# Two layers of attention and experts on one core: projection weights loaded during the first attention, its products in another order, denominators counted by TensorE alone

### Which function is being tuned?

```python
# first layer, attention
q, k, v = split(h @ Wqkv.T)
attn = softmax((q @ k.T) / sqrt(32))
ctx = attn @ v
x = x + ga * (ctx @ Wproj.T + bproj)
# first layer, experts
h = layernorm(x) * (1 + cb) + sb
probs = softmax(h @ gate_w)
top_p, top_i = top_k(probs, 2)
out = sum over the two experts of top_p * (gelu(h @ w1[e] + b1[e]) @ w2[e] + b2[e] + gelu(h @ wd[e]) @ wu[e])
out = out + 0.2 * (gelu(h @ sw1 + sb1) @ sw2 + sb2 + gelu(h @ swd) @ swu)
x = x + gb * out
```

### What does the change do?

The first batch's V is held in the buffer that later takes `wproj`, and `wproj` is loaded when the 13th group has been weighed. GpSimd's sums go away; `count` is made for each of the four tiles of `prob`, directly behind its `weigh`. The order of products within a group is another, and so is the place of ScalarE's copies. In the next stage the projections, the transposes of x for the first region and the router's passes are interleaved otherwise, and the norm steps of batches 2 and 3 move to other steps of the first region. The signatures of the two functions take `wproj`, and `load_v` writes to `v[b]`.

```diff
@@ -490,21 +490,23 @@
     loaded, v_loaded = [k.sem(f"a0_stack_loaded{i}") for i in range(RING)], [k.sem(f"a0_v_loaded{b}") for b in range(B)]
-    x_loaded = k.sem("x_loaded")
+    x_loaded, w_loaded = k.sem("x_loaded"), k.sem("a0_wproj_loaded")
     consts, zero_ready, zero_stored = k.sem("a0_consts"), k.sem("zero_ready"), k.sem("zero_stored")
...
     st_full, p_ready = k.sem("a0_st_full"), k.sem("a0_p_ready")
-    weighed, summed, den_part = k.sem("a0_weighed"), k.sem("a0_summed"), k.sem("a0_den_part")
+    weighed, den_part = k.sem("a0_weighed"), k.sem("a0_den_part")
     ctx_taken, den_taken, recip_done, ctx_done = (
...
         stacks = k.sb("a0_stacks", [P, RING, 2, 4, S], F32R, stack=st)
-        v = k.sb("a0_v", [P, B, TB, D], stack=st)
+
+        v_rest = k.sb("a0_v", [P, B - 1, TB, D], stack=st)
+        v = [wproj] + [v_rest[:, b, :, :] for b in range(B - 1)]
         ones, zeros = k.sb("a0_ones", [P, HN], stack=st), k.sb("zero_rows", [P, 1, D], stack=st)
         mx, neg = k.sb("a0_max", [P, 16], stack=st), k.sb("a0_neg_max", [16, P], F32R, stack=st)
-        prob, sums = k.sb("a0_prob", [P, TB, 4, S], stack=st), k.sb("a0_prob_sums", [P, 2, 4, S], stack=st)
+        prob = k.sb("a0_prob", [P, TB, 4, S], stack=st)
         ctx_raw, den_raw = k.sb("a0_ctx_raw", [P, 2, S], stack=st), k.sb("a0_den_raw", [P, 2, S], stack=st)
@@ -557,7 +559,10 @@
                         load_stacks(g + RING)
+                sp.wait_ge(weighed, TB * ((QUADS - 1) * B + 1))
+                sp.dma_start(wproj[:, :, :], ins["wproj"]).then_inc(w_loaded, 16)
                 sp.wait_ge(x_loaded, 16 * B)
+                sp.wait_ge(w_loaded, 16)
@@ -568,13 +573,7 @@
                 for g in range(GROUPS):
-                    for p in range(2):
-                        for a in range(4):
-                            pool.wait_ge(p_ready, 16 * g + 8 * p + a + 5)
-                            if g > 0:
-                                pool.wait_ge(den_part, 2 * g + p - 1)
-                            pool.tensor_tensor(sums[:, p, a, :], prob[:, 2 * p, a, :], prob[:, 2 * p + 1, a, :],
-                                               ALU.add).then_inc(summed, 1)
+                    pool.wait_ge(p_ready, 16 * g + 16)
@@ -618,17 +617,17 @@
                         col = g // B * P + HN * a
-                        mm = pe.matmul(ctx[HN * a:HN * (a + 1), :], v[:, g % B, t, col:col + HN], prob[:, t, a, :],
+                        mm = pe.matmul(ctx[HN * a:HN * (a + 1), :], v[g % B][:, t, col:col + HN], prob[:, t, a, :],
                                        start=(t == 0), stop=(t == TB - 1))
...
-                def count(g, p):
-                    pe.wait_ge(summed, 8 * g + 4 * p + 4)
-                    if p == 0 and g > 0:
+                def count(g, t):
+
+                    if t == 0 and g > 0:
                         pe.wait_ge(den_taken, g)
                     for a in range(4):
-                        mm = pe.matmul(den[HN * a:HN * (a + 1), :], ones[:, :], sums[:, p, a, :],
-                                       start=(p == 0), stop=(p == 1))
+                        mm = pe.matmul(den[HN * a:HN * (a + 1), :], ones[:, :], prob[:, t, a, :],
+                                       start=(t == 0), stop=(t == TB - 1))
                     mm.then_inc(den_part, 1)
@@ -640,41 +639,43 @@
-                    for s in range(5):
+                    for s in range(4):
                         ahead(s)
+                    for s in range(4):
                         score_t(g, s)
+                    ahead(4)
                     ahead(5)
+                    score_t(g, 4)
+                    ahead(6)
+                    ahead(7)
+                    score_t(g, 5)
                     weigh(g, 0)
-                    ahead(6)
-                    score_t(g, 5)
-                    ahead(7)
-                    score_t(g, 6)
+                    count(g, 0)
                     ahead(8)
-                    score_t(g, 7)
-                    if g > 0:
-                        count(g - 1, 1)
                     ahead(9)
-                    score_t(g, 8)
+                    for s in (6, 7, 8):
+                        score_t(g, s)
                     ahead(10)
-                    weigh(g, 1)
                     ahead(11)
                     score_t(g, 9)
+                    weigh(g, 1)
+                    count(g, 1)
                     ahead(12)
-                    score_t(g, 10)
                     ahead(13)
-                    score_t(g, 11)
+                    for s in (10, 11):
+                        score_t(g, s)
                     ahead(14)
+                    ahead(15)
+                    for s in (12, 13):
+                        score_t(g, s)
                     weigh(g, 2)
-                    ahead(15)
-                    score_t(g, 12)
+                    count(g, 2)
+                    score_t(g, 14)
                     if g + 1 < GROUPS:
                         turn_max(g + 1)
-                    score_t(g, 13)
-                    count(g, 0)
-                    score_t(g, 14)
                     score_t(g, 15)
                     weigh(g, 3)
-                count(GROUPS - 1, 1)
+                    count(g, 3)
@@ -691,7 +692,7 @@
                 def take_den(g):
-                    act.wait_ge(den_part, 2 * g + 2)
+                    act.wait_ge(den_part, 4 * g + 4)
                     act.copy(den_raw[:, g % 2, :], den[:, :]).then_inc(den_taken, 1)
@@ -699,24 +700,20 @@
-                        act.wait_ge(weighed, 4 * g + t - 3)
-                        act.wait_ge(summed, 8 * g - 7 + 4 * (t // 2) + a)
+                        act.wait_ge(den_part, 4 * g + t - 3)
                     act.activation(prob[:, t, a, :], scT[:, n % 2, :], ACT.Exp, scale=NORM).then_inc(p_ready, 1)
...
                         take_ctx(g - 1)
-                    for s in range(9):
-                        weights(g, s)
                     if g > 0:
                         take_den(g - 1)
-                    for s in range(9, 13):
+                    for s in range(15):
                         weights(g, s)
...
                         negate(g + 1)
-                    for s in range(13, 16):
-                        weights(g, s)
+                    weights(g, 15)
                 take_ctx(GROUPS - 1)
@@ -1159,7 +1156,7 @@
         assert NT == FC
-        wproj, bias = sb("wproj", [P, KC, D]), sb("bproj", [P, D])
+        bias = sb("bproj", [P, D])
         x_raw, y_sb = late[:, 0:5, :], late[:, 5:10, :]
@@ -1289,7 +1286,6 @@
-                sp.dma_start(wproj[:, :, :], ins["wproj"]).then_inc(proj_loaded, 16)
                 sp.dma_start(bias[:, :], ins["bproj"].broadcast_to([P, D])).then_inc(proj_loaded, 16)
@@ -1322,7 +1318,7 @@
                     for c in range(FC):
-                        if isinstance(v, int) and v == 0 and c == 1:
+                        if isinstance(v, int) and v == 0 and c == 4:
                             norm.scale(pool, B - 1)
@@ -1357,7 +1353,7 @@
                         if first:
-                            pe.wait_ge(router.t_taken, 2 * TB)
+                            pe.wait_ge(router.t_taken, TB)
                     elif c in (None, 1):
@@ -1430,13 +1426,13 @@
-                            router.tensor(pe, 2)
                             for a in range(2, STEPS - 1):
...
                                 output(a - 1, (a - 1) % 2, used)
-                                if a == 5:
+                                if a == 2:
+                                    router.tensor(pe, 2)
+                                if a == 7:
                                     router.tensor(pe, 3)
-                            count()
                             return last_steps(used)
@@ -1450,6 +1446,8 @@
                         hidden(STEPS - 1, 0, used)
+                        if isinstance(v, int) and v == 0:
+                            count()
                         if not after:
@@ -1479,17 +1477,20 @@
-                pe.wait_ge(proj_loaded, 32)
                 for n in range(10):
...
                 router.tensor(pe, 0)
-                for n in range(10, 14):
+                for n in (10, 11):
                     project(n // TB, n % TB)
+                for c in (0, 1):
+                    turn(0, 4, c, first=True)
+                for n in range(12, NT):
+                    project(n // TB, n % TB)
+                for c in (2, 3):
+                    turn(0, 4, c, first=True)
+
+                pe.wait_ge(xt_split, KC)
                 router.tensor(pe, 1)
-                for n in range(14, NT):
-                    project(n // TB, n % TB)
-                for c in range(KC):
-                    turn(0, 4, c, first=True)
                 loops(pe, body)
@@ -1533,12 +1534,14 @@
                                 step(c // 8, c % 8, used)
-                                if c == 0:
+                                if c == 1:
```

(62 more changed lines are left out.)

### What does the profiler show before the change?

The page is one execution under the profiler, slowest core; times in us unless marked ns, Lnnn a source line. Parts: engine busy times, 40 slices in busy tenths (PEclk is TensorE's granted clock), DMA queues, the critical chain, the costliest instruction groups (busy, mean ns, idle before and its releaser), DMA issues. The chain is left out here.

```text
span 2690.9 us, 30802 instructions
## 1 busy us (share of the span) xinstructions
PE 2273.4 (84%) x10163; PEld 1633.3 (61%) x10164; DVE 1174.8 (44%) x1882; ACT 746.6 (28%) x1282; POOL 738.9 (27%) x616
## 2 busy tenths in 40 slices
PE   6995888877899999999999999999656770999980
PEld 4672333335777878989878888887524440566640
DVE  3333777645464444343444434444257752111114
ACT  4222555512222223222232322222212220212211
POOL 0002666534122622111222112122244414000016
PEclk8996999987999999999999999999877775999995
DMA  6538476241233643131331322213242217411215
GB/s 250 204 142 234 134 213 183 63 153 52 97 128 117 245 166 114 63 118 49 135 135 62 135 94 104 104 62 145 78 156 86 88 41 252 172 65 62 67 63 186
DMA packets 105384, 337.72 MB, mean 126 GB/s; under 512 B 10176, under 2 KB 10560, under 8 KB 89088
## 3 DMA queue, kind: packets, MB, share of 16 engines
q1 hardware_dynamic: 79072, 253.31, 28.0%
q0 software_dynamic: 18736, 64.50, 6.5%
q10 hardware_dynamic: 7504, 19.01, 1.8%
HBM read 240.62 MB, written 96.03 MB: 125 GB/s over the span
## 5 line engine op out<-in xcount | busy, mean ns | idle before, releaser
L1332 POOL TENSOR_TENSOR e_w_lo<-e_w_raw,e_w_hi 128x512 fp32r<-128x512 f32 x192 | 261.0, 1359 | 955.8 <-ACT e_w_hi L1525 955.8
L1381 PE MATMUL e_h<-e_x_hi,e_w_hi 128*128 128x512 f32 (+1 forms) x1024 | 362.8, 354 | 22.4 <-ACT e_branch_g_raw L1517 13.9
L1382 PE MATMUL e_h<-e_x_lo,e_w_hi 128*128 128x512 f32 (+1 forms) x1024 | 360.1, 352 | 0.0
L1383 PE MATMUL e_h<-e_x_hi,e_w_lo 128*128 128x512 f32 (+1 forms) x1024 | 360.0, 352 | 0.0
L1634 DVE CAST e_g_hi<-e_g_raw 128x640 fp32r<-128x640 f32 (+1 forms) x192 | 90.6, 472 | 603.4 <-ACT e_g_raw L1517 602.8
L1420 PE MATMUL e_y<-e_w_hi,e_g_hi 128*128 128x512 f32 x832 | 329.4, 396 | 0.0
L1421 PE MATMUL e_y<-e_w_lo,e_g_hi 128*128 128x512 f32 x832 | 325.0, 391 | 0.0
L1422 PE MATMUL e_y<-e_w_hi,e_g_lo 128*128 128x512 f32 x832 | 324.7, 390 | 0.0
L1517 ACT ACTIVATE e_g_raw<-e_h,e_b_sb 128x512 f32<-128x512 f32 (+1 forms) x256 | 155.8, 609 | 449.2 <-PE e_h L1383 441.4
L1525 ACT ACTIVATE e_w_hi<-e_w_raw 128x512 fp32r<-128x512 f32 x192 | 121.3, 632 | 377.4 <-PE e_y L1422 372.5
L1381 PEld LDWEIGHTS e_h<-e_x_hi,e_w_hi 128*128 128x128 f32 x1024 | 193.8, 189 | 52.1 <-DVE e_w_lo L1624 12.6
(11 more groups left out here) (273 smaller groups left out, 3187.6 us busy)
## 6 DMA issues: line engine op xcount, KB each, us to landing
e_w_raw<-in_w SPq DMA_DIRECT2D x96, 1024.0 KB, 6.8
dispatch<-zero_rows POOLq DMA_DIRECT2D x19, 1024.0 KB, 9.8
qk_parts<-a_parts SPq DMA_DIRECT2D x16, 1024.0 KB, 4.3
a_stacks<-qk_parts SPq DMA_DIRECT2D x32, 512.0 KB, 8.0
wmod_sb<-in_wmod SPq DMA_DIRECT2D x12, 1024.0 KB, 8.2
ctx_t<-dispatch SPq DMA_DIRECT2D x8, 1280.0 KB, 7.9
expert_out<-ctx_t ACTq DMA_DIRECT2D x8, 1280.0 KB, 8.4
e_x<-dispatch SPq DMA_DIRECT2D x39, 256.0 KB, 2.6
```

Source lines behind the costliest of these rows:

```text
L1332: pool.tensor_tensor(w2l[:, c % 2, :], w2_raw[:, c // GROUP % 2, c % GROUP, :], w2h[:, c % 2, :].bitcast(F32), ALU.subtract).then_inc(w2_s ...
L1381: pe.matmul(out, wh[:, c, :], xh[:, c, rows], start=(c == 0), stop=False)
L1382: pe.matmul(out, wh[:, c, :], xl[:, c, rows], start=False, stop=False)
L1383: mm = pe.matmul(out, wl[:, c, :], xh[:, c, rows], start=False, stop=(c == KC - 1))
```

### How fast was the old version?

| what | value |
|---|---|
| median of three runs | 2695.81 us (2684.65 to 2701.72) |
| the profiled execution | 2692.72 us |
| its span | 2690.9 us |
| TensorE busy | 2273.4 us, 84% |
| VectorE busy | 1174.8 us, 44% |
| ScalarE busy | 746.6 us, 28% |
| GpSimd busy | 738.9 us, 27% |
| granted TensorE clock, mean | 0.919 |
| GpSimd sums of `prob` (L576) | 128, 167.5 us, 1325 ns each |
| maxima (L731) | 128, 153.9 us, 1223 ns each |
| exponentials (L704) | 256, 144.4 us, 596 ns each |
| 300 to 400 us, attention | TensorE 88.40 busy, VectorE 76.17, ScalarE 56.55, GpSimd 65.76; clock 1.00 |
| 600 to 650 us, behind it | TensorE 37.84 of 50 busy, VectorE 31.66, ScalarE 11.26, GpSimd 21.48; clock 0.78 |
| 650 to 700 us | TensorE 38.35 of 50 busy, VectorE 22.00, ScalarE 13.81, GpSimd 12.51; clock 0.80 |

### What happened to the run time?

The edit saved 0.74% of the run time.

| | before | after |
|---|---|---|
| median | 2693.49 us (9 runs) | 2672.56 us (9 runs, 2670.14 to 2681.13) |
| ratio | | 0.9926, 95% interval 0.9906 to 0.9945 |
| profiled execution | 2692.72 us | 2670.2 us |
| its span | 2690.9 us | 2668.4 us |
| TensorE busy | 2273.4 us | 2287.1 us |

By the ratio the kernel is 0.74% faster, about 20 us, and its time is inside the stated range; the gain was put at 12 us.

A forecast was written before the change was run, and what follows sets the result against it. The prediction held that no engine is full in attention and that the alternation of TensorE's blocks and two score banks sets its pace. It summed +6 - 2.5 - 5.5 - 10 = -12 us, giving 2684 us, range 2664 to 2704.

The forecast's parts named there:

- the four terms that had a size in it: Attention +6 us, last count -2.5 us, projection's start -5.5 us, stage behind it -10 us.
- the fifth, put at 0: First expert steps: VectorE's added work, about 11 us, taken as 0 in sum, at worst +10 us.
- The attention, put at +6 us: Attention: two added counts cost TensorE 2 us per group, regrouping returns most; 18.9 us period, +0.4 us over 15 groups.
- The last count, put at -2.5 us: Attention's end: the last count no longer waits for GpSimd, -2.5 us.
- The projection's start, put at -5.5 us: Start of the projection: it finds its weights already loaded, -5.5 us.
- The interleaved projections and transposes, put at -10 us: Behind the projection's start: spread x transposes hide most of a 10.4 us VectorE wait, third router pass moves; -10 us.
- The first expert steps, put at 0: First expert steps: VectorE gets about 11 us more norm work where TensorE already lost 8.5 us to it; taken as 0.
- the prediction's fear of VectorE's added work: First expert steps: at worst +10 us; with starved attention (+32 us), about 2715 us; slower by over 1% given 0.08.

### Why was the prediction right, and which term was wrong?

**The main cause.** The gain comes from the stage behind the attention: the projection with its norm and router, and the first steps of the shared expert. With only that stage's part of the change put into the kernel before, the kernel took 2677.98 us against 2694.8 us, a ratio of 0.9934; the whole change has 0.9926 (0.9906 to 0.9945). Between the first projection and the store of the first region's output that kernel took 198.11 us and the changed one 198.06, against 216.42 before. 11.6 us of that are gained up to the first product with w1, and 6.8 us behind it. The attention's part and the early load of the projection weights nearly cancel: taken against that same kernel, they add 7.4 us up to the last count of denominators (327.75 against 320.35) and take 6.5 us off the way from there to the projection (6.88 against 13.36). The sum was put at -12 us. In the two profiles the four terms that had a size in it measured -13.8 us together, and the fifth, put at 0, measured -6.8.

**The attention, put at +6 us, right in kind and somewhat low.** The step was that two more counts per group cost TensorE 2 us and that regrouping gives most of it back, with a period of 18.9 us for 18.5. The traces show 19.04 for 18.52. The two terms can be taken apart: with two of the four counts made over 8 columns in place of 512 (which leaves keys out of the denominators and is a price only), the period was 17.39 us. So with two whole counts per group, as many as before, the new order without GpSimd's sums is 1.1 us faster than the old one with them, and making the other two whole brings 1.65 us back. From the first score to the last weighing the attention is 6.45 us longer than in the profile before, but 9.4 us or more longer than in three other kernels with the old attention (317.15 to 317.46 us). With the attention's part alone the kernel was 0.33% slower (0.19% to 0.47%). GpSimd's sums, 167.5 us of its busy time, ended no wait of TensorE in the attention but the last, and none of ScalarE, so there was little to earn by taking them out.

**The last count, put at -2.5 us: right.** It measured -2.0 us. It had waited 1.81 us for the last of GpSimd's sums.

**The projection's start, put at -5.5 us: right in the whole change.** The first projection comes 6.7 us sooner after the last count. Alone it is worth little: with only the load moved, the kernel's ratio was 0.9991 (0.9977 to 1.0005). There the projection started 5.8 us sooner after the last count, but VectorE's first bias addition, which waits for other small loads, only 2.8 us sooner (18.3 us behind the last count for 21.1), and TensorE still stood 10.42 us for VectorE ahead of the third block of transposes of x. Of the start, 2.2 us were left at the first product with w1. TensorE also ran part of that stretch at the lower clock and was busy in it for 2.7 us more. In the whole change the start is kept: from the projection on it takes as long as the kernel with the late projection and the new stage (198.06 and 198.11 us).

**The interleaved projections and transposes, put at -10 us: right in size, with only part of the reason.** From the first projection to the first product with w1 it is 11.6 us less. TensorE's waits there were 10.4, 3.2 and 1.4 us before, and 2.2 and 1.6 us after. The prediction gave this to transposes spread between projections and to the third router pass leaving the front. The router pass has no part in it: it lies behind the first product with w1 in both kernels (it begins at 657.95 us before and 653.95 after). And VectorE's order changed with TensorE's. Before, the split of x that the third block of transposes waits for stood behind VectorE's shift of batch 2:

```profile
633.76 5.60 DVE L855 TENSOR_TENSOR n_h<-n_h,n_mod 128x512 f32<-128x512 f32 x4 [2.67 <-POOL n_h L849]
...
640.90 1.29 DVE L1607 TENSOR_TENSOR e_x_lo<-e_h,e_x_hi 128x512 fp32r<-128x512 f32 x2
```

After, the split of x comes first, and that shift runs in the first expert steps:

```profile
616.58 1.29 DVE L1611 TENSOR_TENSOR e_x_lo<-e_h,e_x_hi 128x512 fp32r<-128x512 f32 x2
...
641.12 4.54 DVE L852 TENSOR_TENSOR n_h<-n_h,n_mod 128x512 f32<-128x512 f32 x4
645.58 0.41 DVE L1626 CAST e_w_hi<-e_w_raw 128x512 fp32r<-128x512 f32 x1
```

The shift and the idle time ahead of it, 8.27 us, had stood between VectorE's last bias addition and the split. The prediction counted the moved norm steps as a cost only. How much of the 11.6 us belongs to them and how much to TensorE's own order isn't shown, as no run has one without the other.

**The first expert steps, put at 0: this step failed.** The prediction took TensorE's wait of 8.5 us for VectorE's weight split in these steps for the price of VectorE's norm work there, and so expected it to stay or to grow with more such work. The stretch, from the first product with w1 to the store of the first region, measured -6.8 us. The releaser of the wait was VectorE's weight split, but VectorE had stood idle for 8.34 us itself, for the branch weights of the next region, whose DMA was issued only at 683.20 us, behind the stores of the last rows. One number in the change, the step at which VectorE takes those weights (4 before, 12 after), removes that wait. With this number alone changed in the kernel before, the stretch fell from 120.28 to 112.00 us and the kernel had a ratio of 0.9951 (0.9935 to 0.9967). The norm work moved into the steps does have a price: in the kernel after, TensorE waits for the weight split for 5.0 us in this stretch, 4.38 of them up to 646.78 us, where VectorE had just run the moved shift from 641.12 to 645.58. In the sum this shows as only 1.5 us (113.49 against 112.00), since TensorE was busy for 3.5 us less in the kernel after (107.22 against 110.72) with the same number of products, at a granted clock of 0.97 for 0.93. So the prediction's fear of VectorE's added work had something to it, but the term for the DMA, -8.3 us, was missing.

The Trainium skill, in "PSUM — Partial Sum Buffer", section "Engine vs sequencer instructions", says that VectorE's queue is strictly first in, first out. The trace agrees: the next split of w1 ran only at 690.73 us, behind the wait for the branch weights. Its data lay ready, for with the branch split moved the same split ran at 676.04 us, ahead of the next load of weights, which was issued at 679.17.

**The clock.** TensorE's granted clock changes several times in these stages. In the kernel before it was 0.83 from 650 to 660 us, 0.66 from 660 to 670 and 1.00 from 670 to 680; after, the same three windows had 0.98, 1.00 and 1.00. A product that stands 0.23 us from the next at the higher level (2.4 GHz) stands 0.43 us from it at the lower (1.2 GHz). From 664.58 us on TensorE ran products of 512 columns without a gap, and from 669.40 on they came at 0.23 us for 0.43. The Trainium skill, in "TensorE: Matmul & The Clock Gate", section "What's actually happening", says that the throttled state is the default and that activity releases it. These rows agree. Fewer waits can thus give back more than the waits: between the first projection and the store TensorE waited 25.0 us before and 10.6 after, 14.4 less, and was busy for 3.8 us less with the same products (187.53 for 191.34), where the stretch is 18.4 us shorter. It isn't always so: with the branch split late the wait of 8.5 us went, and the stretch shrank by 8.3.

The clock also makes small gains uncertain. The old stage, from the first projection to the store, took 216.42 us in the kernel before, 220.04 with the load moved and 223.88 with the attention's part alone, and TensorE's busy time in it was 191.34, 193.74 and 197.67 us. With two counts made small the first expert steps took 120.30 us for 113.49, in code that is the same. Why the clock fell where it did isn't settled.

**What stays open.** The single parts don't add up: by the ratios +9, -2 and -18 us make -11 (by the medians +10, -2 and -17 make -8), and the change brought -20. In its own stretch each part does alone nearly what it does in the whole: 328.70 us from the first score to the last count with the attention's part alone and 327.75 in the change, 7.77 and 6.88 us from there to the projection with the load moved, 198.11 and 198.06 us from there to the store with the new stage. In the profiles the rest lies outside these stretches: 7.5 us of loss behind the attention with the attention's part alone and 3.6 us with the load moved, both in the old stage at a lower clock, and the last stage's jumps, told below. Whether medians of many executions hold these losses in full isn't shown.

### What carries over to other kernels?

Where a wait is put down to an engine, look at what that engine was doing just then: if it stood idle, the wait belongs to what it stood for, and an instruction in its queue whose data come late should go behind those whose data are there. If it was busy, look at which of its jobs stood ahead of the one waited for, and whether they could come later: here the stage gained by a new order on TensorE and VectorE together, while the load ahead of it, moved alone, gave nothing that the interval shows. Moving sums from an idle engine to TensorE costs their time in full where TensorE's order sets the pace, even if it shows gaps: each whole count in place of a small one cost 0.82 us of a group's period, and one holds TensorE for 0.81 us longer.

### What did the runs show of the hardware?

Four float32 products of 32 output rows each, side by side, hold TensorE for 1.0 us when something else follows, and for 0.88 to 0.89 us when another such block follows (400.86 to 401.75); a block over 8 columns holds it for 0.16 us.

The gathers of the last stage, 32 indirect DMAs of 0.95 us on GpSimd, hold a few that take over 5 us, in unchanged code. The profile before had three:

```profile
2635.83 5.18 POOL L2313 DMA_INDIRECT out_rows<-expert_out,route_gather_row  x1 [0.30 <-issue]
...
2651.42 5.83 POOL L2313 DMA_INDIRECT out_rows<-expert_out,route_gather_row  x1 [0.30 <-issue]
...
2666.64 5.84 POOL L2313 DMA_INDIRECT out_rows<-expert_out,route_gather_row  x1 [0.30 <-issue]
```

Of the seven profiles of this case four had three such gathers and three had two, and the last stage, from the first gather to the end, follows their number: 71.5 to 71.8 us with three, 65.9 to 66.5 us with two. Before it was 71.7 us (2619.21 to 2690.9), after 66.2, with the late branch split 65.9 (2610.14 to 2676.0). What makes these gathers long isn't shown. The executions of one kernel lie 5 to 18 us apart here, and such jumps can be a part of that; stretches of the trace ahead of them tell small effects better than whole times.
